# Projection matmuls counted in three parts of a slot, and a new place for every step of attention, norm and scores

**Profile.** One profiled execution on the slowest core, in us unless ns is written; L12 is line 12 of the kernel. 1 busy time (PEld: TensorE's weight loads), 2 busy tenths in 40 slices (PEclk: granted clock), 3 DMA queues, 4 the chain that ended last, 5 costly groups with the idle time before them and its releaser, 6 DMA issues.

```text
span 2518.7 us, 77573 instructions
## 1 busy us (share of the span) xinstructions
PE 2227.9 (88%) x19968; PEld 1419.3 (56%) x19968; DVE 1856.1 (74%) x10314; ACT 2062.4 (82%) x7816; POOL 1516.8 (60%) x2439
## 2 busy tenths in 40 slices
PE   3699999899989899998999998999998999999977
PEld 1455555565555555555555555555555555555545
DVE  4577777777777777777777777787777787777756
ACT  3688888788888888888888888888888898888867
POOL 3366556576556676565675565675566665566645
PEclk9899999999999999999999999999999999999989
DMA  7476565576564676564675665675655765655631
GB/s 173 99 138 131 103 130 114 117 140 122 111 129 106 121 143 110 116 121 116 125 135 110 121 122 115 128 135 109 120 119 113 137 131 106 125 116 119 120 76 50
DMA packets 461104, 300.48 MB, mean 119 GB/s; under 512 B 228433, under 2 KB 460881, under 8 KB 460881
## 3 DMA queue, kind: packets, MB, share of 16 engines
q1 hardware_dynamic: 460880, 298.45, 59.6%
HBM read 71.83 MB, written 25.17 MB: 39 GB/s over the span
## 4 chain that ended last, share of the span: by engine, by line
PE 38%; DVE 22%; issue 16%; ACT 10%; POOL 5%; DMA 4%; SPq 3%; DVEq 1%; ACTq 0%; POOLq 0%
PE job_bank L775 19%; PE pt_bank L798 6%; PE o_bank L815 4%; DVE neg L603 4%; ACT probs L507 4%; DMA h<-h_rows 4%; PE score_bank L788 3%; DVE stats L624 2%; DVE live L650 2%; DVE part_lo L664 2%; ACT probs_t L545 2%; ACT part_hi L519 1%; POOL pair_sum L450 1%; PE post_bank L849 1%; DVE row_sum L644 1%
## 5 line engine op out<-in xcount | busy, mean ns | idle before, releaser
L507 ACT ACTIVATE probs<-neg,neg_max 128x128 f32<-128x128 f32 x3072 | 1189.5, 393 | 87.2 <-DVE neg_max L603 87.2
L775 PE MATMUL job_bank<-h,w_hi 128*128 128x512 f16 x2304 | 734.0, 382 | 128.9 <-DMA h<-h_rows 59.7
L545 ACT ACTIVATE probs_t<-pt_bank 128x512 f32<-128x512 f32 x768 | 452.2, 589 | 218.8 <-PE pt_bank L798 211.7
L507 ACT ACTIVATION_READ_ACCUMULATOR probs<-neg,neg_max 128x1 f32 x3072 | 592.1, 193 | 0.0
L775 PE MATMUL job_bank<-w_hi,h 128*128 128x384 f16 x1536 | 420.5, 329 | 92.4 <-DVE part_lo L664 60.8
L798 PE MATMUL pt_bank<-ident,probs 128*128 128x128 f32 x3072 | 468.2, 275 | 17.7 <-ACT probs_t L545 17.5
L798 PEld LDWEIGHTS pt_bank<-ident,probs 128*128 128x128 f32 x3072 | 379.3, 142 | 157.0 <-ACT probs L507 31.3
L775 PE MATMUL job_bank<-h,w_lo 128*128 128x512 f16 x1152 | 439.0, 381 | 0.0
L475 POOL TENSOR_TENSOR o_lo<-o_norm,o_hi 128x384 f16<-128x384 f32 x128 | 117.2, 916 | 482.5 <-ACT o_hi L552 482.5
L775 PEld LDWEIGHTS job_bank<-h,w_hi 128*128 128x128 f16 x2304 | 202.6, 98 | 308.0 <-issue 92.0
L450 POOL TENSOR_TENSOR pair_sum<-neg 128x256 f32<-128x256 f32 x384 | 280.2, 730 | 153.3 <-DVE neg_max L603 139.6
(11 more groups left out here) (58 smaller groups left out, 3600.6 us busy)
## 6 DMA issues: line engine op xcount, KB each, us to landing
stack<-part_hi SPq DMA_DIRECT2D x768, 128.0 KB, 3.3
stack<-part_lo SPq DMA_DIRECT2D x384, 128.0 KB, 3.4
x_norm<-in_x SPq DMA_DIRECT2D x32, 768.0 KB, 6.1
x_res<-in_x SPq DMA_DIRECT2D x32, 768.0 KB, 4.8
out_x<-result SPq DMA_DIRECT2D x128, 192.0 KB, 1.9
adj<-in_adj SPq DMA_DIRECT2D x64, 256.0 KB, 3.1
h<-h_rows SPq DMA_TRANSPOSE x256, 3.6
stack<-in_L_gnn_Wq SPq DMA_DIRECT2D x2, 576.0 KB, 7.4
```

The lines of the kernel that those rows point to most:

```text
L507: last = act.activation(probs[c % 2][:, h, :], neg[c % 2][:, h, :], ACT.Exp, bias=neg_max[:, b, first + h:first + h + 1], scale=-1.0, accu ...
L545: act.activation(probs_t[b % 2][:, first:first + HC, :].rearrange("p h q -> p (h q)"), pt_bank[:, :], ACT.Copy).then_inc(probs_t_ready, 1)
L775: last = pe.matmul(to, stationary, moving, start=(m == 0), stop=(m == MATMULS - 1))
```

**Timings so far.**

- time, median of 3: 2521.08 us
- time of the profiled execution / its span: 2520.48 us / 2518.7 us
- TensorE matmul busy: 2227.9 us (88%)
- ScalarE busy: 2062.4 us (82%)
- VectorE busy: 1856.1 us (74%)
- GpSimd busy: 1516.8 us (60%)
- chain that ended last: PE 38%, DVE 22%, issue 16%, ACT 10%

**Reference program.**

```python
h = relu(layernorm(x))
x = x + L0(h, adj)        # q,k,v = h@W+b; scores = q@k/sqrt(32) + beta*adj,
                          # -9e15 where adj <= 0; softmax over keys; probs @ v
h = relu(layernorm(x))
x = x + L1(h, adj)        # q,k,v = h@W.T (v + b); a = q@k*384**-0.5 + adj;
                          # rows that are all zero give zero; softmax; (probs @ v) @ Wo.T + bo
```

**Change tried.** PROJ becomes three counts for each slot, one for each part. Every step gets a place, (slots after its chunk or norm slot, place within the slot), and each engine walks the places 0 to 4 (TensorE), 0 to 3 (ScalarE) or 0 to 2 (VectorE, GpSimd). The high part of a job that ends in the first or second part of a slot is made in the same slot after the exponentials, its low part after the biased scores of that slot. Scores move to the end of TensorE's slot, the output projection from four slots after its chunk to five, the transpose of the normed rows from four to three. The bodies of the steps move into functions; one changes: inv_wide is made in one operation from live and inv1, and inv_live is dropped.

```diff
-PROJ = ((3, 4, 10, 3, 5, 10, 8, 5, 11, 11, 7, 13), (8, 6, 10, 8, 4, 10, 3, 4, 13, 5, 5, 14))
+PROJ = (
+    ((1, 0, 1), (1, 0, 2), (3, 3, 2), (4, 0, 2), (0, 0, 4), (8, 0, 0), (7, 2, 5), (0, 0, 0),
+     (7, 7, 0), (4, 1, 0), (8, 3, 2), (0, 1, 12)),
+    ((0, 6, 0), (2, 6, 0), (0, 7, 1), (7, 0, 5), (0, 4, 0), (9, 1, 6), (2, 2, 0), (1, 0, 2),
+     (2, 7, 4), (0, 0, 2), (4, 0, 0), (7, 0, 3)),
+)
+
+HIGH_AT = ((0, 1), (0, 1), (1, 0))
+LOW_AT = ((0, 2), (0, 2), (1, 2))
 MATMULS = 3 * KC
 
 
 NORM_SLOTS = (0, 2, 3, 5)
+
+STATS_AT = (0, 1)
+MOMENTS_AT = (1, 1)
+CENTRE_AT = (1, 2)
+SPLIT_AT = (2, 0)
+TURN_H_AT = (3, 1)
+SCORES_AT = 4
+INVERSE_AT = (2, 0)
+WEIGH_AT = (2, 3)
+TURN_INV_AT = (2, 3)
+INV_T_AT = (2, 2)
+O_T_AT = (3, 0)
+O_NORM_AT = (3, 2)
+O_HI_AT = (4, 0)
+O_LO_AT = (3, 1)
+TURN_ROWS_AT = (3, 4)
+O_ROWS_AT = (4, 0)
+X_MID_AT = (4, 1)
+OUT_AT = (5, 1)
+RESULT_AT = (6, 0)
+STORE_AT = (9, 0)
+KEEP_SLOTS = (3, 5, 7, 9)
 
 
 class Unit:
...
-    def parts(self, s):
+    def part(self, s, r):
 
         if self.project is None:
-            return (), (), ()
-        first = sum(self.counts()[:s])
-        todo = [divmod(m, MATMULS) for m in range(first, first + self.counts()[s])]
-        one = (len(todo) + 2) // 3
-        if s == SLOTS - 1:
-            one = (len(todo) + 1) // 2
-        return todo[:one], todo[one:2 * one], todo[2 * one:]
-
-    def jobs_done(self, s):
-
-        if self.project is None or s < 0:
             return []
-        return [j for part in self.parts(s) for j, m in part if m == MATMULS - 1]
+        first = sum(sum(c) for c in self.counts()[:s]) + sum(self.counts()[s][:r])
+        return [divmod(m, MATMULS) for m in range(first, first + self.counts()[s][r])]
+
+    def jobs_due(self, at, s, place):
+
+        return [j for t in (s - 1, s) if 0 <= t < SLOTS for r in range(3) if at[r] == (s - t, place)
+                for j, m in self.part(t, r) if m == MATMULS - 1]
 
...
-def finished(p, s, lag):
-
-    u, c = unit_of_chunk(p, s - lag)
-    if u is None or c % KC != KC - 1:
+def finished(p, s, place, at):
+
+    u, c = unit_of_chunk(p, s - at[0])
+    if u is None or place != at[1] or c % KC != KC - 1:
         return None, 0
     return u, c // KC
 
 
...
-        inv_live = sb("inv_live", [P, HEADS])
...
+                    for place in range(4):
+                        if place == 1 and p.attend is not None:
+                            exponentials(p.attend, s)
+                        u, c = unit_of_chunk(p, s - 1)
+                        if place == 2 and u is not None:
+                            copy_turned(u, c)
+                        u, b = finished(p, s, place, INV_T_AT)
+                        if of_layer(u, b, 1):
+                            copy_inverse(u, b)
+                        u, b = finished(p, s, place, O_HI_AT)
+                        if of_layer(u, b, 1):
+                            high_o(u, b)
+                        u, b = normed_in(p, s, place, CENTRE_AT)
+                        if u is not None:
+                            centre(u, b)
+                        for j in p.jobs_due(HIGH_AT, s, place):
+                            if j < QK_JOBS:
+                                high_part(p.project, j)
...
+            def norm_moments(u, b):
...
-                dve.wait_ge(live_done, n)
-                dve.tensor_tensor(inv_live[:, :], live[:, :], inv1[:, :], ALU.mult).then_inc(inv_live_done, 1)
                 if some(n - 1):
                     dve.wait_ge(inv_turned, n - 1)
-                dve.wait_ge(inv_live_done, n)
-                dve.tensor_copy(inv_wide[:, :, :],
-                                inv_live[:, :].unsqueeze(2).to_broadcast([P, HEADS, HEAD])).then_inc(inv_wide_ready, 1)
+                dve.wait_ge(live_done, n)
+                dve.tensor_tensor(inv_wide[:, :, :], live[:, :].unsqueeze(2).to_broadcast([P, HEADS, HEAD]),
+                                  inv1[:, :].unsqueeze(2).to_broadcast([P, HEADS, HEAD]),
+                                  ALU.mult).then_inc(inv_wide_ready, 1)
...
+                for s in range(SLOTS + 1):
+                    for place in range(3):
+                        if s == SLOTS:
+
+                            for j in p.jobs_due(LOW_AT, s, place):
+                                take_v(p.project, j - QK_JOBS)
+                            continue
+                        u, c = unit_of_chunk(p, s + 1)
+                        if place == 1 and u is not None:
+                            biased_scores(u, c)
+                        u, b = finished(p, s, place, O_T_AT)
+                        if of_layer(u, b, 0):
+                            take_o(u, b)
+                        u, b = finished(p, s, place, O_NORM_AT)
+                        if of_layer(u, b, 1):
+                            norm_o(u, b)
+                        for j in p.jobs_due(LOW_AT, s, place):
+                            if j < QK_JOBS:
+                                low_part(p.project, j)
+                            else:
+                                take_v(p.project, j - QK_JOBS)
+                        if p.bias is not None and s == bias_slot and place == 0:
+                            build_bias(p.bias)
+                        u, b = finished(p, s, place, RESULT_AT)
+                        if of_layer(u, b, 1):
+                            make_result(u, b)
+                        u, b = finished(p, s, place, O_ROWS_AT)
+                        if of_layer(u, b, 0):
+                            make_rows(u, b)
+                        u, b = normed_in(p, s, place, MOMENTS_AT)
+                        if u is not None:
+                            norm_moments(u, b)
+                        u, b = finished(p, s, place, INVERSE_AT)
+                        if u is not None:
+                            inverse_sums(u, b)
+                        u, b = normed_in(p, s, place, STATS_AT)
+                        if u is not None:
+                            norm_stats(u, b)
...
-                    one, two, three = p.parts(s)
-                    u, b = finished(p, s, 4)
-                    if of_layer(u, b, 0):
-                        turn_rows(u, b)
-                    for j, m in one:
-                        project(p.project, j, m)
-                    u, c = unit_of_chunk(p, s - 1)
-                    if u is not None:
-                        turn_probs(u, c)
-                    u, c = unit_of_chunk(p, s + 2)
-                    if u is not None:
-                        scores(u, c)
-                    for j, m in two:
-                        project(p.project, j, m)
-                    u, b = finished(p, s, 2)
-                    if u is not None:
-                        weigh_values(u, b)
-                    if of_layer(u, b, 1):
-                        turn_inverse(u, b)
-                    for j, m in three:
-                        project(p.project, j, m)
-                    u, b = finished(p, s, 4)
-                    if of_layer(u, b, 1):
-                        project_out(u, b)
+                    for place in range(5):
+
+                        u, c = unit_of_chunk(p, s + 2)
+                        if place == SCORES_AT and u is not None:
+                            scores(u, c)
+                        u, b = finished(p, s, place, TURN_ROWS_AT)
+                        if of_layer(u, b, 0):
+                            turn_rows(u, b)
+                        u, b = finished(p, s, place, WEIGH_AT)
+                        if u is not None:
+                            weigh_values(u, b)
+                        u, b = finished(p, s, place, TURN_INV_AT)
+                        if of_layer(u, b, 1):
+                            turn_inverse(u, b)
+                        u, b = finished(p, s, place, OUT_AT)
+                        if of_layer(u, b, 1):
+                            project_out(u, b)
+                        if place in (0, 2, 3):
+                            for j, m in p.part(s, (0, 2, 3).index(place)):
+                                project(p.project, j, m)
+                        u, c = unit_of_chunk(p, s - 1)
+                        if place == 1 and u is not None:
+                            turn_probs(u, c)
```

More of the change, by code:

```diff
@@ L155, in unit_of_chunk, with normed_in @@
     return p.attend, s
-def finished(p, s, lag):
-    u, c = unit_of_chunk(p, s - lag)
-    if u is None or c % KC != KC - 1:
+def finished(p, s, place, at):
+    u, c = unit_of_chunk(p, s - at[0])
+    if u is None or place != at[1] or c % KC != KC - 1:
         return None, 0
     return u, c // KC
-def normed_in(p, s, lag):
-    if p.norm is None or s - lag not in NORM_SLOTS:
+def normed_in(p, s, place, at):
+    if p.norm is None or place != at[1] or s - at[0] not in NORM_SLOTS:
         return None, 0
-    return p.norm, NORM_SLOTS.index(s - lag)
+    return p.norm, NORM_SLOTS.index(s - at[0])
 def chunk(u, c):
@@ L303, in build @@
         inv1_done = sem("inv1_done")
```

(128 more changed lines are left out.)

56 lines of the change are left out of this document (removed).

**After the run.** Change in run time: -6.0%.

The kernel takes 2370.46 us (median of 4 runs, 2368.63 to 2371.92) where the kernel before took 2521.08 us: 150.6 us less, ratio 0.9403, 95% interval 0.9387 to 0.9419. The forecast was 43 us less.

A forecast was written before the change was run, and what follows sets the result against it. TensorE was taken to set the pace, busy 68.85 us of a 75.70 us turn. Saving 1.4 us of its 6.3 us waits over some 31 turns gives 43 us: 2521 - 43 = 2478 us, range 2420 to 2545 us.

The forecast's parts named there:

- TensorE sets the pace, and its waits are what can be won: Steady loop: TensorE is busy 68.85 us of a 75.70 us turn; its gaps are about 6.85 us, short waits.
- A quarter of 6.3 us a turn will go: TensorE's listed waits in the loop, together about 6.3 us a turn: roughly a quarter goes, put at 1.4 us.
- A wait costs its idle time only: TensorE in the loop: the sum counted only gaps, about 6.3 us a turn listed; the 68.85 us busy stay.
- Parts handed over in the same slot shorten the waits for part_lo: Jobs ending in a slot's first two parts: same-slot hand-over shortens part_lo waits, 25.4 and 6.8 us per ten turns.
- Removing inv_live shortens the chain to the longest wait: VectorE's inverse: dropping one small operation takes 0.67 us out of the chain that ends in TensorE's longest wait.
- The transposes a slot earlier, the output a slot later: Row transpose queued a slot earlier, output projection a slot later when its input is surely there; no separate size given.
- The other side: a slot of 16 beside a slot of none starves an engine: Uneven slots run ScalarE or TensorE dry: 1 us lost in some 62 phases, 2583 us; chance of slower 0.24.

**Why the prediction was right in direction and wrong in size.**

**The cause of the outcome.** TensorE does the same matmuls and stands still less: in ten turns of the loop its idle time fell from 66.7 to 23.8 us and the turns from 758.9 to 711.8 us, 4.7 us a turn or 132 us over 28 turns at this rate; the phases outside the loop gave the other 19 us. No one step makes this. Undone alone in the kernel after, the old output places cost 99 us (2469.6 us), the old hand-over of the job banks 87 us (2457.5 us), the old norm and transpose places 70 us (2440.8 us), the old counts 26 us (2396.1 us) and the old inverse steps 6 us (2376.5 us, not clear of noise), while the old place of the scores gains 21 us (2349.6 us). Hand-over, norm and output alone make 80 us of the 150.6 us (2441.4 us); the rest is their fit with the other three groups. What is shown is that the output places, the hand-over, the norm places and the counts are needed, and how much each is worth in this company. With the old output places TensorE's wait for the inverse sums goes from 22.0 to 41.5 us in ten turns, behind a longer idle time of VectorE at the start of each loop turn (3.60 to 4.99 us against 2.68 to 3.21 us); why VectorE stands longer there stays open.

**TensorE sets the pace, and its waits are what can be won.** Right, in the sense that its idle time was what the change won back. The chain that ended last went from 38% to 72% TensorE as the time fell.

**A quarter of 6.3 us a turn will go.** This is the step that failed. The forecast listed the waits and then took a share of them that no row carried; it wrote 1.4 us, where a quarter of 6.3 is 1.6. In fact TensorE's idle time fell by 4.3 us a turn (66.7 less 23.8, over ten), 64% of all of it, and the waits before projection matmuls and scores are no longer listed at all.

**A wait costs its idle time only.** The sum counted so, and this was too little. In the trace a 512-column matmul is recorded with 0.38 us, and two with 0.59 us, so each further one takes 0.21 us and the last one's 0.17 us of tail is counted as busy although no further matmul overlaps it when a wait follows. The kernel before has 100 listed waits in ten turns and the kernel after 10: an estimate of 90 times 0.17, about 15 us in ten turns, for tails that hide in the busy time. By the formulas of the Trainium skill ("TensorE: Matmul & The Clock Gate", sections "Single matmul latency" and "Back-to-back issue gap") a warm matmul of 512 columns takes an estimated 379 ns alone and follows another after 216 ns; the trace agrees with 0.38 us and 0.21 us. The second section also has about 131 ns a matmul for a stream with weight loads; the measured 0.21 us decides here.

**What was not in the sum: the clock takes some back.** One wait grew, from 6.6 to 22.0 us in ten turns, and behind its 2.08 us without work the granted clock was 0.51 for 3.4 us, the 1.2 GHz level. There are eight such stretches in the ten turns after and two before, each of about 3.4 us at half clock, so each costs an estimated 1.7 us: 13.6 against 3.4 us, a loss of 10 us. The sum for ten turns is then 42.9 us for idle time, an estimated 15 for tails, less an estimated 10 for the clock: 48 against the measured 47.2 us. The run with the old counts has no such stretch, and its same matmuls are busy 677.0 us instead of 688.0 us; it has 50 listed waits, whose tails are in its busy time, so this difference alone is not the cost of the clock.

**Parts handed over in the same slot shorten the waits for part_lo.** Right: 32.8 us in ten turns before, none listed after, and 20.6 us again with the old hand-over.

**Removing inv_live shortens the chain to the longest wait.** Not shown. The 0.67 us that the forecast read in the chain is not typical of inv_live: the median of its 128 executions in the kernel before is 0.17 us. With inv_live and the old places of the inverse back together the kernel loses 6 us, not clear of noise; inv_live alone was not put back.

**The transposes a slot earlier, the output a slot later.** Right in sign, far too small in the sum: 70 us with the norm steps and 99 us with the other output steps. The forecast had no price for them.

**The other side: a slot of 16 beside a slot of none starves an engine.** A real danger. With the counts alone in the kernel before the time was 2568.4 us, 46 us slower (forecast for such an outcome: 2583 us), but not by a lack of probabilities, for which TensorE has no listed wait there. The main new wait is one for the low part of the normalised values before the output projection: 16.3 us in ten turns, where the kernel before lists none; the waits for part_lo are 36.5 us against 32.8. The slots were also misread: the empty slot stands between two of 14 matmuls, and the one of 16 between two of 4. With the steps moved along the counts are worth 26 us. The range of 2420 to 2545 us missed the result since it was drawn around a share that was guessed.

**What to carry to other kernels.**

When one engine is busy 91% of a loop and the rest of its time is many short waits, the bound for a reordering is all of that idle time plus a matmul's tail for each wait, not a modest share; put the optimistic end of the range there. In this case it was 66.7 us and an estimated 17 us of tails in ten turns, of which 47.2 us were won. Judge an order of steps as a whole: counts that cost 46 us in the old order gained 26 us in the new one, and three groups that each cost 70 to 99 us when undone gave only half of the gain when applied alone. The engine named by a wait need not be the step to move: undoing norm or output showed itself almost only as a wait for the inverse, and gathering many short waits into one of 2 us or more can cost clock as well: eight stretches at half clock in ten turns, where there had been two.

**What the runs showed of the hardware.**

A single stretch of 2.08 us without matmuls was followed by 3.4 us at a granted clock of 0.51, and one of 4.28 us, with the old output places, by 4.4 us at 0.50. Of ten gaps of 1.98 to 2.50 us in the kernel after eight were followed by such a stretch, of ten of 2.02 to 2.03 us in the kernel before two. The Trainium skill ("TensorE: Matmul & The Clock Gate", "What's actually happening") names the two levels, 1.2 and 2.4 GHz, that these rows show.

VectorE stands idle once a turn, at the first instruction of the loop body, with nothing in the trace that releases it. Timeline of VectorE in the kernel after (the last operations of one turn, the first of the next):

```profile
1247.89 1.01 DVE L724 SCALAR_TENSOR_TENSOR v<-job_bank,bv_rows 128x384 f32<-128x384 f32 x2
1251.59 0.06 DVE L621 MEMSET carrier_v<- 128x1 f32 x1 [2.68 <-issue]
```

In ten turns it was 2.63 to 2.88 us in the kernel before, 2.68 to 3.21 us in the kernel after and 3.60 to 4.99 us with the old output places. In the kernel after inv_wide is made 2.5 us later in the same queue, and TensorE's one remaining wait of each turn is the one for it: 1.98 us behind the 2.68 us shown, 2.08 us behind 2.79 us, 2.50 us behind 3.21 us, and 0.7 us less than VectorE's idle time in all ten turns. So VectorE's stand at the start of the turn is the next thing to look at in this kernel. That it is the cost of turning the loop is a reading of its place; it was not tried.
